# First layer of the channel mix as one fp32 product in place of three products of halves

### What is the reference?

```python
x = x + r * y                                   # end of the time mix: "x2"
xp = jnp.concatenate([x[:, -1:], x[:, :-1]], axis=1)
xn = _layernorm(x, g2, b2)
kk = xn @ W_cm
kk = kk * cmk4 + xp4 * (1.0 - cmk4)
rr = jax.nn.sigmoid(xn * cmr + xp * (1.0 - cmr))
vv = jnp.square(jax.nn.relu(kk)) @ W_cp
x = x + rr * vv
...
qkv = x @ in_proj_w.T + in_proj_b               # then attention over t, router, 8 experts, layernorm
```

### What was edited?

The split is gone. `cm_scale` writes the scaled x2 in fp32 to SBUF instead of a PSUM bank, `cm_gate` reads it there, and each hidden tile is one plain fp32 product with the fp32 weights. The set-up subtraction for the weights' low half goes as well. `HOME` and the order of the lists of GpSimd, ScalarE, VectorE and TensorE are new throughout, which is cut here to a few lines.

```diff
-        xg2 = sb("xg2", [128, 2, N], F32R)
-        wcm2 = sb("wcm2", [128, 2, FF * C], F32R)
+        xg = sb("xg", [128, N])
+        wcm = sb("wcm", [128, FF * C])
...
-            "cv": "60053764",
-            "hid": "61711601142770145360517653751506",
-            "mlp": "66214061",
+            "cv": "10046715",
+            "hid": "45615604515707350624247174300127",
+            "mlp": "51046376",
...
-                a.copy(wcm2[:, 0, :], boot[:, U_CM:U_ROWS]).then_inc(s_whi, 1)
+                a.copy(wcm[:, :], boot[:, U_CM:U_ROWS]).then_inc(s_whi, 1)
...
-            def cm_xhi(j):
-
-                act.wait_ge(s_nrm["c"], j + 1)
-                after(act, s_kk, 4 * j)
-                a.copy(xg2[:, 0, :], ps("cv", j)[:, :]).then_inc(s_xhi, 1)
...
-            def setup_wlo():
-                dve.wait_ge(s_whi, 1)
-                v.tensor_tensor(wcm2[:, 1, :], boot[:, U_CM:U_ROWS], wcm2[:, 0, :], ALU.subtract).then_inc(s_wcm, 1)
...
             def cm_scale(j):
                 dve.wait_ge(s_kept["c"], j + 1)
                 dve.wait_ge(s_rstd["c"], j + 1)
-                v.tensor_tensor(ps("cv", j)[:, :], xn[:, :], ps("cv", j)[:, :], ALU.mult).then_inc(s_nrm["c"], 1)
-
-            def cm_xlo(j):
-                dve.wait_ge(s_xhi, j + 1)
-                v.tensor_tensor(xg2[:, 1, :], ps("cv", j)[:, :], xg2[:, 0, :], ALU.subtract).then_inc(s_xlo, 1)
+                after(dve, s_kk, 4 * j)
+                after(dve, s_tr, j)
+                v.tensor_tensor(xg[:, :], xn[:, :], ps("cv", j)[:, :], ALU.mult).then_inc(s_nrm["c"], 1)
 
             def cm_gate(j):
-                dve.wait_ge(s_xhi, j + 1)
+                dve.wait_ge(s_nrm["c"], j + 1)
                 dve.wait_ge(s_xpr, j + 1)
-                v.scalar_tensor_tensor(xpr[:, :, :], v3(ps("cv", j)[:, :]), V("cmr"), xpr[:, :, :],
+                v.scalar_tensor_tensor(xpr[:, :, :], v3(xg[:, :]), V("cmr"), xpr[:, :, :],
                                        ALU.mult, ALU.add).then_inc(s_tr, 1)
...
             def cm_hidden(j, f):
                 if f == 0:
                     if j == 0:
-                        pe.wait_ge(s_wcm, 1)
-                    pe.wait_ge(s_xlo, j + 1)
-                for wp, xp in PARTS:
-                    ins = t.matmul(ps("hid", 4 * j + f)[:, :], wcm2[:, wp, f * C:f * C + C], xg2[:, xp, :], start=(wp + xp == 0),
-                                   stop=(wp == 1))
+                        pe.wait_ge(s_whi, 1)
+                    pe.wait_ge(s_nrm["c"], j + 1)
+                ins = t.matmul(ps("hid", 4 * j + f)[:, :], wcm[:, f * C:f * C + C], xg[:, :], start=True, stop=True)
                 ins.then_inc(s_kk, 1)
```

More of the change, by code:

```diff
@@ L236, in build @@
         HOME = {
[L237 to L243, removed]
-            "cv": "60053764",
-            "hid": "61711601142770145360517653751506",
-            "mlp": "66214061",
[L247 to L264, removed]
+            "xT": "06216470",
+            "xlT": "17121475",
+            "zT": "21265325",
+            "k": "36022170",
+            "v": "55447213",
+            "r": "47376555",
+            "cc": "55523575",
+            "cv": "10046715",
+            "hid": "45615604515707350624247174300127",
+            "mlp": "51046376",
+            "ac": "15307264",
+            "av": "61234440",
+            "q": "33133015",
+            "kq": "40504476",
+            "vq": "17017343",
+            "sc": "74243605",
+            "sT": "43376617",
+            "aT": "47042651",
+            "ex": "4153415363434702010310530532470564217617476702707047160336136136",
+            "out": "61320436",
+            "hv": "61066320",
+            "lg": "41141712",
+            "mk": "61141125",
+            "pre": "6307243024010314174272737363176314135634416050531536241756241752",
+            "moe": "62122403",
+            "ev": "71427760",
+            "oT": "74101341",
+            "bo": "0",
         }
@@ L440, in _ @@
[L440 to L443, removed]
+            tm_bm(0); tm_am(0); tm_kcarry(0); tm_dcarry(0); tm_bb(0); tm_dl(0); tm_kcarry(1); tm_bm(1); tm_am(1)
+            tm_bv(0); tm_dcarry(1); tm_df(0); tm_bb(1); tm_aacarry(0); tm_dl(1); tm_bv(1); tm_kcarry(2); tm_bm(2)
@@ new lines, in _ @@
+            tm_dcarry(5); tm_bb(5); tm_dl(5); tm_bv(5); tm_aacarry(5); tm_df(5); at_add(1, 2); cm_xs(4); ex_out(0)
+            at_add(1, 3); at_add(1, 4); at_add(1, 5); tm_kcarry(6); tm_bm(6); tm_am(6); tm_dcarry(6); at_hlo(1)
+            tm_bb(6); tm_dl(6); at_add(2, 0); tm_bv(6); tm_aacarry(6); tm_df(6); cm_xs(5); at_add(2, 1)
+            at_add(2, 2); at_add(2, 3); at_add(2, 4); at_add(2, 5); at_add(3, 0); at_add(3, 1); at_add(3, 2)
+            at_add(3, 3); at_add(3, 4); at_add(3, 5); ex_out(1); at_hlo(2); tm_kcarry(7); tm_bm(7); tm_am(7)
@@ L446, in _ @@
+            at_hlo(7); ex_out(5); ex_out(6); ex_out(7)
         @block.scalar
@@ new lines, in _ @@
+            tm_z(1); tm_xlT(1); tm_lnd(0); tm_thr(0); tm_zT(1); tm_xT(2); tm_r1(2); tm_thr(1); tm_lnq(2); tm_a(1)
+            tm_b(1); tm_r12(2); tm_alpha(0); tm_alpha1(0); tm_th(0); tm_lnd(1); tm_xlT(2); tm_z(2); tm_zT(2)
+            tm_alpha(1); tm_alpha1(1); tm_th(1); tm_xT(3); tm_r1(3); tm_thr(2); tm_lnq(3); tm_a(2); tm_b(2)
+            tm_xlT(3); cm_prev(0, 0); tm_r12(3); cm_prev(0, 1); tm_lnd(2); ln_square(0, "c"); tm_z(3)
+            ln_rstd(0, "c"); ln_keep(0, "c"); tm_zT(3); tm_alpha(2); tm_alpha1(2); tm_th(2); tm_r1(4); cm_tanh(0)
@@ new lines, in _ @@
+            ln_rstd(0, "h"); tm_a(5); cm_prev(3, 1); at_attn(1); tm_b(5); at_hhi(0); ln_square(2, "a")
+            ln_keep(2, "a"); cm_tanh(3); cm_relu(3, 0); at_mask(0); cm_relu(3, 1); ex_gelu(0, 0); tm_lnd(5)
+            ex_gelu(0, 1); ex_gelu(0, 2); ex_gelu(0, 3); tm_r1(6); tm_alpha(5); tm_alpha1(5); tm_lnq(6); tm_th(5)
+            ex_gelu(0, 4); ex_gelu(0, 5); ex_gelu(0, 6); ex_gelu(0, 7); tm_thr(5); tm_r12(6); ln_keep(0, "e")
+            ln_square(0, "e"); ln_rstd(2, "a"); ln_rstd(0, "e"); tm_z(6); ln_square(4, "c"); ex_affine(0)
@@ new lines, in _ @@
+            ex_gelu(1, 0); ex_gelu(1, 1); ex_gelu(1, 2); tm_r12(7); tm_alpha(6); tm_alpha1(6); ex_gelu(1, 3)
+            at_st(3); tm_th(6); tm_z(7); ex_gelu(1, 4); cm_prev(5, 0); ex_gelu(1, 5); ex_gelu(1, 6); at_exp(3)
+            ex_gelu(1, 7); ln_square(5, "c"); ln_keep(5, "c"); ln_rstd(5, "c"); ln_keep(1, "e"); at_attn(3)
+            ln_square(1, "e"); ln_rstd(1, "e"); ex_affine(1); ln_square(2, "h"); cm_relu(5, 0); cm_relu(5, 1)
+            ln_rstd(2, "h"); cm_relu(5, 2); cm_relu(5, 3); cm_prev(5, 1); tm_xlT(7); ex_store(1); cm_tanh(5)
@@ new lines, in _ @@
+            ex_gelu(3, 1); ln_rstd(2, "e"); ex_gelu(3, 2); ex_gelu(3, 3); ex_affine(2); ln_rstd(5, "a")
+            ex_gelu(3, 4); ex_gelu(3, 5); ex_gelu(3, 6); ex_store(2); cm_prev(6, 1); ln_square(4, "h")
+            ln_square(6, "c"); ex_gelu(3, 7); ln_rstd(6, "c"); at_qkv(5, 0); ln_rstd(4, "h"); ln_keep(6, "c")
+            at_qkv(5, 1); at_qkv(5, 2); ln_square(7, "c"); ln_keep(7, "c"); cm_prev(6, 0); at_hhi(4)
+            ln_rstd(7, "c"); cm_relu(6, 0); at_st(5); cm_relu(6, 1); at_mask(4); ln_keep(3, "e"); ln_square(3, "e")
@@ new lines, in _ @@
+            at_exp(5); cm_relu(6, 2); ex_gelu(4, 0); ln_rstd(3, "e"); cm_relu(6, 3); cm_tanh(6); at_attn(5)
+            ex_gelu(4, 1); cm_prev(7, 1); ex_gelu(4, 2); cm_prev(7, 0); cm_tanh(7); ln_square(6, "a")
+            ln_keep(6, "a"); cm_relu(7, 0); cm_relu(7, 1); ln_rstd(6, "a"); ex_affine(3); at_qkv(6, 0)
+            cm_relu(7, 2); at_qkv(6, 1); at_qkv(6, 2); ex_store(3); ex_gelu(4, 3); ln_square(5, "h"); cm_relu(7, 3)
+            at_st(6); ln_rstd(5, "h"); ex_gelu(4, 4); at_exp(6); ln_square(7, "a"); at_hhi(5); ln_keep(7, "a")
@@ new lines, in _ @@
+            ln_rstd(5, "e"); ln_keep(5, "e"); ex_store(4); ex_gelu(6, 2); at_mask(7); ex_affine(5); ex_gelu(6, 3)
+            ex_gelu(6, 4); ex_gelu(6, 5); ex_gelu(6, 6); ex_store(5); ex_gelu(6, 7); ex_gelu(7, 0); ex_gelu(7, 1)
+            ex_gelu(7, 2); ln_keep(6, "e"); ln_square(6, "e"); ex_gelu(7, 3); ln_rstd(6, "e"); ex_gelu(7, 4)
+            ex_gelu(7, 5); ex_gelu(7, 6); ex_gelu(7, 7); ex_affine(6); ln_square(7, "e"); ln_rstd(7, "e")
+            ln_keep(7, "e"); ex_store(6); ex_affine(7); ex_store(7)
@@ new lines, in _ @@
+            cm_relu2(2, 1); cm_relu2(2, 2); tm_aa(4); at_pv(0, 0); at_pv(0, 1); at_pv(0, 2); at_pv(0, 3)
+            at_pv(0, 4); at_pv(0, 5); at_pv(0, 6); at_pv(0, 7); cm_kk(2, 3); tm_y(4); at_smax(1); at_sub(1); tm_k(5)
+            tm_mscan(5); cm_relu2(2, 3); at_y(0); at_ssum(1); at_soft(1); ln_parts(3, "c"); cm_o1(2)
+            ln_parts(0, "h"); cm_xres(2); cm_scale(3); at_h(0); at_alo(1); cm_gate(3); cm_kk(3, 0); at_logits(0)
+            at_route(0); at_pv(1, 0); at_pv(1, 1); at_pv(1, 2); cm_kk(3, 1); at_pv(1, 3); tm_d(5); cm_relu2(3, 0)
@@ new lines, in _ @@
+            cm_relu2(4, 1); cm_kk(4, 2); cm_gate(4); ln_parts(1, "h"); at_ssum(2); at_soft(2); at_h(1); cm_kk(4, 3)
```

(119 more changed lines are left out.)

352 lines of the change are left out of this document (92 added, 260 removed).

### Where does the old version spend its time?

The page is one execution under the profiler, slowest core; times in us unless marked ns, Lnnn a source line. Parts: engine busy times, 40 slices in busy tenths (PEclk is TensorE's granted clock), DMA queues, the critical chain, the costliest instruction groups (busy, mean ns, idle before and its releaser), DMA issues.

```text
span 453.6 us, 5638 instructions
## 1 busy us (share of the span) xinstructions
PE 382.5 (84%) x1670; PEld 211.2 (47%) x1670; DVE 336.3 (74%) x696; ACT 326.9 (72%) x587; POOL 169.0 (37%) x160
## 2 busy tenths in 40 slices
PE   1666636778777899989999998999989999999992
PEld 1352313334333465455555554545555564656541
DVE  4586967998999998888969539868999676743100
ACT  3468598977974277996785886997864495678583
POOL 2323446344332735232667304335222570173001
PEclk9956695698996999998999999999999999999996
DMA  7400000000000000010000000100000000001001
GB/s 213 154 1 24 23 25 23 1 1 1 23 1 1 0 0 2 1 29 19 1 1 11 14 0 1 25 0 2 0 11 14 1 1 0 1 1 25 23 1 46
DMA packets 10350, 8.19 MB, mean 18 GB/s; under 512 B 832, under 2 KB 9808, under 8 KB 10192
## 3 DMA queue, kind: packets, MB, share of 16 engines
q1 hardware_dynamic: 10320, 7.83, 6.0%
HBM read 5.73 MB, written 2.10 MB: 17 GB/s over the span
## 4 chain that ended last, share of the span: by engine, by line
PE 58%; DVE 17%; ACT 10%; issue 8%; POOL 2%; DMA 2%; SPq 0%; POOLq 0%; DVEq 0%; ACTq 0%
PE p L1363 12%; PE p L1348 10%; PE p L1315 6%; PE p L1275 3%; PE p L1294 3%; PE p L1188 3%; PE p L1350 3%; PE p L1269 2%; PE p L1286 2%; ACT ztok L508 2%; DMA xtok<-x 2%; PE p L1207 2%; DVE prod L1063 2%; DVE p L986 2%; PE p L1241 2%
## 5 line engine op out<-in xcount | busy, mean ns | idle before, releaser
L415 POOL TENSOR_TENSOR prod<-prod 128x512 f32<-128x512 f32 (+1 forms) x48 | 70.7, 1482 | 66.4 <-DVE prod L1063 65.0
L458 ACT ACT_TABLE_LOAD x53 | 68.0, 1283 | 1.7 <-PEq L1558 0.7
L1348 PE MATMUL p<-h,w 128*128 128x512 f32 x192 | 64.7, 462 | 0.2 <-ACT kv L652 0.2
L1363 PE MATMUL p<-he,wt 128*128 128x512 f32 x128 | 61.8, 600 | 0.0
L694 ACT ACTIVATE he<-p,be_c 128x512 f32<-128x512 f32 x64 | 42.3, 687 | 25.4 <-PE p L1350 13.4
L1063 DVE TENSOR_TENSOR prod<-p,kv 128x512 f32<-128x512 f32 x64 | 40.6, 684 | 7.4 <-PE p L1315 7.3
L1348 PEld LDWEIGHTS p<-h,w 128*128 128x128 f32 x192 | 35.0, 190 | 14.4 <-issue 7.6
L1315 PE MATMUL p<-attn,spread 128*128 128x512 f32 x128 | 39.2, 439 | 0.3 <-DVE prod L1063 0.3
L1020 DVE TENSOR_TENSOR prod<-p,kv 128x1024 f32<-128x1024 f32 x32 | 37.3, 1216 | 1.4 <-ACT kv L652 1.4
L1269 PE MATMUL p<-xg,wcm 128*128 128x512 f32 x96 | 31.7, 466 | 6.9 <-DVE df L935 2.3
L1275 PE MATMUL p<-kk,wt 128*128 128x512 f32 x64 | 32.4, 610 | 1.1 <-DVE kk L992 0.9
(11 more groups left out here) (213 smaller groups left out, 828.5 us busy)
## 6 DMA issues: line engine op xcount, KB each, us to landing
xtok<-x SPq DMA_DIRECT2D x16, 128.0 KB, 2.9
out<-otok SPq DMA_DIRECT2D x16, 128.0 KB, 2.4
prod<-setup_only SPq DMA_DIRECT2D x1, 1536.0 KB, 8.2
wt<-weights SPq DMA_DIRECT2D x1, 576.0 KB, 8.3
wt<-weights SPq DMA_DIRECT2D x1, 256.0 KB, 3.5
pen<-penalty_rows SPq DMA_DIRECT2D x1, 256.0 KB, 10.2
cst<-consts SPq DMA_DIRECT2D x1, 197.5 KB, 2.9
...
```

The costliest lines, as they stand in the source:

```text
L415: g.tensor_tensor(a, a, b, ALU.add).then_inc(s_add, 1)
L458: a.preload_act_table_set(functions)
L1348: t.matmul(ps("pre", 8 * j + e)[:, :], w1[:, wp, e * C:e * C + C], h2[j % 2][:, hp, :], start=(wp + hp == 0), stop=False)
L1363: t.matmul(ps("moe", j)[:, :], wt[:, W_2 + e * C:W_2 + e * C + C], he[:, (8 * j + e) % 3, :], start=False, stop=(e == E - 1)).then_inc(s_m ...
```

### How fast was the old version?

| | |
|---|---|
| median of 3 runs | 453.79 us (453.76 to 454.44) |
| profiled execution, its own time | 455.38 us |
| its span | 453.6 us |
| granted TensorE clock, mean | 0.924 |
| TensorE matmul busy | 382.5 us (84%), 1670 instructions |
| VectorE busy | 336.3 us (74%), 696 instructions |
| ScalarE busy | 326.9 us (72%), 587 instructions |
| GpSimd busy | 169.0 us (37%), 160 instructions |
| chain that ended last | PE 58%, DVE 17%, ACT 10%, issue 8% |

### What was predicted before the run?

The prediction took TensorE to bound the kernel from about 150 us, with VectorE scarcer from 50 to 150 us. It summed 3.6 + 2 - 2.7 to about +3 us, so 456.8 us, in a range of 451.0 to 461.0 us.

### Did it help?

Run time went up by 0.76%.

The changed kernel takes 459.06 us (median of 12 runs) beside 454.72 us for the kernel before (12 runs): the ratio is 1.0076, with a 95% interval of 1.0051 to 1.0102. It is slower by 0.8%: some 3.5 us by the ratio, 4.3 us between the two medians.

A forecast was written before the change was run, and what follows sets the result against it.

The forecast's parts named there:

- the lists: The new lists of the engines, predicted to move the time a microsecond or two either way, with nothing in the sum.
- The price of the fourth pass: On TensorE, one fp32 product (0.86 us) replaces three fp32r products (some 0.70 us): about 0.18 us more a hidden tile.
- How much of it reaches the end: Share of the added TensorE passes that lengthens the kernel: 3.6 us behind 150 us and 2 us before it.
- The 20 tiles behind 150 us: Hidden tiles where TensorE was taken for the bound: their fourth passes were to cost 3.6 us.
- The 5.2 us ahead of 150 us: Fourth passes of 12 hidden tiles at the low clock, 0.44 us each; 2 us of it put on the chain.
- What the removed work gives back: Ahead of 150 us, VectorE spared three chunks' subtractions and a set-up one: 2.7 us; behind it, nearly nothing.
- The other side: From 50 to 150 us, the freed recurrence wins 6 us of TensorE's idle time: 451.5 us; faster by over 0.2%: 0.25.

### Why was the prediction right in number and wrong in its reasons?

**The main cause: the new order of the engines' lists and the new PSUM banks, about 3 us.** With the old order and the old banks, the whole new arithmetic took 455.96 us, ratio 1.0012 (0.9984 to 1.004). With the new order and banks it takes 459.06 us, ratio 1.0076 (1.0051 to 1.0102). At a like granted clock (0.930 to 0.936) they are as far apart: 453.3 to 454.1 us and 456.1 to 460.4 us. With ScalarE's table loads taken away from both (other functions in place of Tanh and Gelu), the lists stay 3.6 us apart (453.67 and 457.31 us). The prediction wrote that the lists "can move a microsecond or two either way" and put nothing into its sum for them. This is the step that failed first: the term put at nothing was most of the outcome, and larger than the two microseconds allowed for it.

**The price of the fourth pass.** The change gives each hidden tile four passes over TensorE in place of three. The prediction had 0.18 us a tile at full clock (its own two figures, 0.86 and 0.70 us, give 0.16 us). With the product alone exchanged, a tile took 0.90 us in place of 0.735 us, so 0.17 us: right. The Trainium skill ("FP8 and Floating Point Precision", section "TensorE Precision Notes") says that true FP32 takes four passes through the array; the trace agrees, with 0.86 us for an fp32 product in a busy stretch where three fp32r products and a bf16 one repeat every 0.92 us.

**How much of it reaches the end.** The prediction put 3.6 us (20 tiles) behind 150 us, where it took TensorE for the bound, and 2 us of 5.2 us (12 tiles) ahead of it on the path: 5.6 us. With the product alone exchanged, the kernel lost 1.2 us (ratio 1.0026, 1.0008 to 1.0044), so this term was 4.4 us too large. That TensorE is the bound from 150 us on was read from windows in which it is busy for 47.74 to 49.15 us out of 50 us. Between 150 and 400 us the kernel before still has 8.3 us of idle TensorE in all. The 20 tiles behind 150 us ask for 3.4 us at 0.17 us each, and the whole kernel lost 1.2 us, so at least 2.2 us of them hid there. Ahead of 150 us TensorE has 53.0 us of idle time (96.98 us busy). In the new lists the fourth pass is worth as little: with three passes in place of four they took 458.29 us, 0.8 us less.

The 5.2 us ahead of 150 us were mis-sized too. The prediction priced all 12 tiles there at the low clock, 0.44 us a pass. But in the kernel before six of them took only 0.91 to 0.97 us a tile, and the other six 1.30 to 1.65 us. And three of those six did not get longer with the product exchanged, as the clock differed there (first the kernel before, then the one with the product alone exchanged):

```profile
100.82 3.91 PE L1269 MATMUL p<-xg,wcm 128*128 128x512 f32 x9 [1.60 <-ACT xl L527]
```

```profile
100.41 2.84 PE L1268 MATMUL p<-xg,wcm 128*128 128x512 f32 x6 [1.61 <-ACT xl L527]
```

The granted clock from 100 to 105 us was 0.66 before, and 1.00 here: four passes a tile took 1.1 us less than three.

**What the removed work gives back.** Predicted: 2.7 us, from VectorE's subtractions ahead of 150 us. Taking out the copies and subtractions, with the product exchanged before and after, moved the kernel from 456.03 to 455.96 us, and the two intervals (1.0008 to 1.0044, 0.9984 to 1.004) overlap. VectorE was relieved of 3.8 us in all, and none of it can be seen in the end. This term was too large as well. The two errors cancelled in part: 5.6 - 2.7 = 2.9 us was forecast for the arithmetic, and 1.1 us was measured for it. The lists, for which the sum had nothing, added 3.1 us. So it is luck that the forecast of 3 us came near the measured 3.5 to 4.3 us.

**The other side.** The rival was that the recurrence, freed of the conversions, would fill TensorE's idle time ahead of 150 us, so that the kernel ends at 451.5 us. With the old lists and the new arithmetic the interval reaches no lower than 0.9984, 0.7 us below the kernel before, and in the new lists the kernel is slower. So neither pair of lists shows the gain.

**The tempting reading of the profile after.** 75 table loads in place of 53 add 28 us to ScalarE, the largest difference on the page. It isn't the cause: with the loads gone from both lists, the distance between them was the same. TensorE's busy time from 200 to 250 us tells the lists apart in every trace (45.2 to 47.0 us with the new ones, 48.4 to 49.1 us with the old ones). In the changed kernel it waits there for 3.6 us, always on VectorE, and with the same arithmetic in the old lists for 0.8 us. But with VectorE's work at that place cut by 2.0 us, and the waits with it to 2.4 us, the kernel did not become faster (459.85 us). The 2.4 us of waits that were left may still be part of the price. Which part of the order or of the banks costs the time is not settled.
